# L1_attn of a four-layer decoder kernel: the rotary low-rank attention moved to the 32-row-tile, transposed form of the other self-attentions

**Trace summary.** One profiled execution on the slowest core, in us unless ns is written; L12 is line 12 of the kernel. 1 busy time (PEld: TensorE's weight loads), 2 busy tenths in 40 slices (PEclk: granted clock), 3 DMA queues, 4 the chain that ended last, 5 costly groups with the idle time before them and its releaser, 6 DMA issues. The chain is left out here.

```text
span 489.9 us, 6261 instructions; the slowest of 8 cores (480.2 to 489.9 us)
## 1 busy us (share of the span) xinstructions
PE 345.0 (70%) x2150; PEld 235.7 (48%) x2150; DVE 217.7 (44%) x713; ACT 132.6 (27%) x287; POOL 87.2 (18%) x106
## 2 busy tenths in 40 slices
PE   1799988782164889448388655879957865775796
PEld 1577765561133557233224234668842443343585
DVE  4946677458647530347662316322237233205000
ACT  2256645640000123110114023212113421123441
POOL 1511121000422000000100400056402003000492
PEclk9999999555557999858579795889979976675899
DMA  7920000000000000394000000196062000000200
GB/s 195 310 100 2 1 1 2 0 1 1 0 0 1 1 0 1 102 326 173 1 0 1 0 2 0 31 202 118 0 233 111 1 1 2 0 0 1 86 1 11
DMA packets 11504, 24.76 MB, mean 51 GB/s; under 512 B 968, under 2 KB 8400, under 8 KB 10320
## 3 DMA queue, kind: packets, MB, share of 16 engines
q1 hardware_dynamic: 11472, 24.36, 16.8%
HBM read 24.15 MB, written 0.20 MB: 50 GB/s over the span
## 5 line engine op out<-in xcount | busy, mean ns | idle before, releaser
L1791 PE MATMUL psum<-L_ffn_hT,experts_L_ffn 128*128 128x256 f32 x192 | 52.4, 420 | 2.3 <-DVE L_ffn_hidden L1865 2.0
L1791 PEld LDWEIGHTS psum<-L_ffn_hT,experts_L_ffn 128*128 128x128 f32 x192 | 40.2, 213 | 10.6 <-issue 3.8
L1779 PE MATMUL psum<-L_ffn_hidden,experts_L_ffn 128*128 128x256 f32 x128 | 32.2, 391 | 5.1 <-POOL L_ffn_hidden L1743 2.6
L130 DVE TENSOR_TENSOR x<-x,psum 128x256 f32<-128x256 f32 (+1 forms) x9 | 4.8, 538 | 55.9 <-PE psum L1814 42.0
L1779 PEld LDWEIGHTS psum<-L_ffn_hidden,experts_L_ffn 128*128 128x128 f32 x128 | 24.7, 195 | 9.4 <-POOL L_ffn_hidden L1743 3.1
L1737 POOL TENSOR_TENSOR L_ffn_hidden<-L_ffn_hidden,L_ffn_spread 128x512 f32<-128x512 f32 x16 | 20.0, 1266 | 34.4 <-DMA L_ffn_spread<-scratch 25.6
L1865 DVE TENSOR_TENSOR L_ffn_hidden<-L_ffn_gate,psum 128x512 f32<-128x512 f32 x17 | 11.7, 687 | 32.2 <-ACT L_ffn_gate L1827 32.0
L1743 POOL TENSOR_TENSOR L_ffn_hidden<-L_ffn_hidden,L_ffn_spread 128x512 f32<-128x512 f32 x16 | 19.7, 1265 | 16.1 <-DMA L_ffn_spread<-scratch 14.8
L1827 ACT ACTIVATE L_ffn_gate<-psum 128x512 f32<-128x512 f32 x17 | 10.2, 597 | 37.5 <-PE psum L1791 37.5
L577 DVE TENSOR_TENSOR l0a_sT<-psum,w_consts 128x1024 f32<-128x1024 f32 x16 | 18.8, 1217 | 2.7 <-PE psum L288 2.7
L1832 ACT ACTIVATE L_ffn_hidden<-psum,w_L_ffn 128x256 f32<-128x256 f32 x32 | 13.4, 471 | 15.8 <-PE psum L1791 15.8
(11 more groups left out here) (493 smaller groups left out, 759.5 us busy)
## 6 DMA issues: line engine op xcount, KB each, us to landing
experts_L_ffn<-in_L_ffn_experts SPq DMA_DIRECT2D x4, 1536.0 KB, 17.3
L_ffn_spread<-scratch SPq DMA_DIRECT2D x8, 512.0 KB, 10.5
experts_L_ffn<-in_L_ffn_experts SPq DMA_DIRECT2D x4, 1024.0 KB, 8.6
x<-in_x SPq DMA_DIRECT2D x4, 256.0 KB, 5.9
experts_L_ffn<-in_L_ffn_experts SPq DMA_DIRECT2D x4, 256.0 KB, 3.9
L_ffn_spread<-scratch SPq DMA_DIRECT2D x1, 1024.0 KB, 5.8
w_L_attn<-in_L_attn SPq DMA_DIRECT2D x1, 896.0 KB, 8.8
w_L_xattn<-in_L_xattn SPq DMA_DIRECT2D x1, 833.0 KB, 15.3
```

Of the source, the lines that this page charges most:

```text
L1779: last = pe.matmul(y_ps, piece(n, j, parts - 1), hidden[:, n % RING, j, :], start=not started, stop=(n == steps - 1 and j == PAIR - 1))
L1791: last = pe.matmul(up_ps(n, i)[:, j * S:(j + 1) * S], piece(n, j, i), hT[:], start=True, stop=True)
```

**Timings so far.**

| | us |
|---|---|
| time, median of 3 runs (lowest to highest) | 492.93 (492.47 to 493.55) |
| time of the profiled execution | 491.23 |
| its span, on the slowest of the 8 cores | 489.9 |
| spans of the 8 cores | 480.2 to 489.9 |
| busy in that span: PE / PEld / DVE / ACT / POOL | 345.0 / 235.7 / 217.7 / 132.6 / 87.2 |
| mean granted TensorE clock of the cores | 0.803 to 0.829 |

**Task.**

```python
B, T = (2, 256)      # heads 16, KV_RANK 32, Q_RANK 64, ROPE_DIM 32, EPS 1e-6
def _apply_rope(x, cos, sin):
    d2 = x.shape[-1] // 2
    x1, x2 = (x[..., :d2], x[..., d2:])
    rot = jnp.concatenate([-x2, x1], axis=-1)
    return x * cos[None, None, :, :] + rot * sin[None, None, :, :]
...
    kv_c = x @ W_kv
    kv_c = kv_c * jax.lax.rsqrt(jnp.mean(kv_c * kv_c, axis=-1, keepdims=True) + EPS) * g_kv
    q_c = x @ W_q
...
    k_content = heads(kv_c @ W_kdec, HEAD_DIM)
    v = heads(kv_c @ W_vdec, HEAD_DIM)
    q_content = heads(q_c @ W_qdec, HEAD_DIM)
    k_rope = heads(x @ W_krope, ROPE_DIM)
    q_rope = heads(q_c @ W_qrope, ROPE_DIM)
...
    q_rope = _apply_rope(q_rope, cos, sin)
    k_rope = _apply_rope(k_rope, cos, sin)
    q = jnp.concatenate([q_content, q_rope], axis=-1)
    k = jnp.concatenate([k_content, k_rope], axis=-1)
    scale = 1.0 / jnp.sqrt(jnp.float32(q.shape[-1]))
    scores = jnp.einsum('bhqd,bhkd->bhqk', q, k) * scale
    causal = jnp.tril(jnp.ones((Tx, Tx), dtype=bool))
    scores = jnp.where(causal[None, None], scores, jnp.float32(-jnp.inf))
    attn = jax.nn.softmax(scores, axis=-1)
    out = jnp.einsum('bhqk,bhkd->bhqd', attn, v)
    out = out.transpose(0, 2, 1, 3).reshape(Bx, Tx, N_HEAD * HEAD_DIM)
    return out @ W_o
```

**Patch.** L1_attn now runs `head_attention` with a new branch, `latent`. The normalised, transposed input is projected to the low-rank queries (twice, on partitions 0 to 63 and 64 to 127) and to the low-rank keys and values. ScalarE squares the latter with a running sum, VectorE takes the inverse root, and ScalarE scales the 32 columns of each token by it before a transpose; the gain g_kv is folded into the up-projection. The rotary channels of queries and keys are made transposed, as four tiles of 128 rows (four heads of 32 channels each), once with the weights and once with their halves swapped; VectorE multiplies the two by cosine and signed sine tables (four operations on 128x1024 elements), and VectorE and GpSimd add them. Each of the six score turns (three for the maxima, three for the exponentials) gets 16 more matmuls, 32 rows by 128 columns, that add the rotary part to the content part. The function `self_attention`, its projections and the constant `of_head` are gone. The weights of L1_attn are 2,721 columns wide instead of 1,792.

```diff
--- before.py
+++ after.py
-def self_attention(nc, net, name, Projections, finish, finish_steps, before=None):
...
-def head_attention(nc, net, name, rows, pair_rope=False):
+RANK_Q, RANK_KV, ROPE, RANK_EPS = 64, 32, 32, 1e-6
+
+
+def head_attention(nc, net, name, rows, pair_rope=False, latent=False):
 
     NARROW, WIDE = slice(0, P), slice(P, S)
     w = net.weights[name]
     ident, ident_bf = net.ident, net.ident_bf
     of_lane, ones_bf = net.of_lane, net.ones_bf
-    scale = D8 ** -0.5
+    scale = (D8 + (ROPE if latent else 0)) ** -0.5
     ps = net.psum
-    A, Z = ps[:, 0:4, :], ps[:, 4:8, :]
     with layer(nc, net, name) as (sem, sb):
...
+        elif latent:
+            low, low_sq = sb("low", [P, S]), sb("low_sq", [P, T, RANK_KV])
+            kv, kvT = sb("kv", [P, T, RANK_KV]), sb("kvT", [RANK_KV, S])
+            power, power_root, power_tmp = sb("power", [P, T]), sb("power_root", [P, T]), sb("power_tmp", [P, T])
+            Wkv = sb("Wkv", [RANK_KV, 2 * P])
+            turned, across = sb("turned", [P, 2, 4, S]), sb("across", [P, 2, 4, S])
+            q_rope, k_rope = sb("q_rope", [P, 4, S]), sb("k_rope", [P, 4, S])
...
         else:
             q_w, k_w, v_w = w["Wq"], w["Wk"], w["Wv"]
...
         hT_ps, q_ps, k_ps, v_ps = ps[:, 4, 0:S], ps[:, 5, :], ps[:, 6, :], ps[:, 7, 0:T * P]
+        if latent:
+            hT_ps, q_ps, k_ps, v_ps = ps[:, 6, 0:S], ps[:, 0, :], ps[:, 2, :], ps[:, 3, 0:T * P]
+            kv_ps, low_ps, kvT_ps = ps[:, 5, 0:T * RANK_KV], ps[:, 7, 0:S], ps[0:RANK_KV, 1, 0:S]
+            rope_ps = tuple(tuple(ps[:, at:at + 2, :].rearrange("p a (g s) -> p (a g) s", s=S) for at in banks) for banks in ((0, 2), (6, 4)))
         mT_ps = ps[:, 7, :].bitcast(BF16)[:, 0:4 * P]
         out_ps = (ps[:, 1, :], ps[:, 0, :])
         rows_ps = (ps[:, 3, :], ps[:, 2, :])
...
         with nc.Block(no_gpsimd_drain=True) as block:
             @block.gpsimd
             def _(pool):
+                if latent:
+                    pool.wait_ge(turned_ready, 2)
+                    pool.tensor_tensor(k_rope[:], turned[:, 0], across[:, 0], ALU.add).then_inc(roped, 1)
                 pool.wait_ge(q_ready, 1)
                 pool.tensor_tensor(qz[:], qT[:].unsqueeze(1).to_broadcast([P, 4, S]), of_lane.unsqueeze(2).to_broadcast([P, 4, S]),
                                    ALU.mult).then_inc(qz_ready, 1)
...
                         for i in range(4):
                             pe.matmul(ps[:, bank + i, :], ident_bf, net.late_keys[:], start=True, stop=False)
                     for i in range(4):
-                        last = pe.matmul(ps[:, bank + i, :], qT[lane(i), queries], kz[lane(i), :, keys], start=not masked, stop=True)
+                        last = pe.matmul(ps[:, bank + i, :], qT[lane(i), queries], kz[lane(i), :, keys], start=not masked, stop=not latent)
+                    if latent:
+                        pe.wait_ge(roped, 2)
+                        for c in range(4):
+                            for i in range(4):
+                                last = pe.matmul(ps[:, bank + i, c * P:(c + 1) * P], q_rope[lane(i), c, queries], k_rope[lane(i), c, keys],
+                                                 start=False, stop=(c == 3))
                     last.then_inc(s1_psum, 1)
 
                 def maxima(t):
...
                             pe.matmul(ps[:, bank + i, :], ident_bf, net.early_queries[:], start=True, stop=False)
                     for i in range(4):
                         pe.matmul(ps[:, bank + i, :], kT[lane(i), keys], qz[lane(i), :, queries], start=not masked, stop=False)
+                    if latent:
+                        for c in range(4):
+                            for i in range(4):
+                                pe.matmul(ps[:, bank + i, c * P:(c + 1) * P], k_rope[lane(i), c, keys], q_rope[lane(i), c, queries],
+                                          start=False, stop=False)
                     pe.wait_ge(mz_ready, 2 - t)
                     for i in range(4):
                         last = pe.matmul(ps[:, bank + i, :], ones_bf[lane(i), :], mz[lane(i), t, :], start=False, stop=True)
...
                     last = pe.transpose(hT_ps[:, t * P:(t + 1) * P], h[:, t, :], ident)
                 last.then_inc(hT_psum, 1)
                 pe.wait_ge(hT_ready, 1)
...
+                if latent:
+                    for t in range(T):
+                        last = pe.matmul(kv_ps[:, t * RANK_KV:(t + 1) * RANK_KV], hT[:, t * P:(t + 1) * P], w["Wkv_low"], start=True, stop=True)
+                    last.then_inc(kv_psum, 1)
+                    pe.matmul(low_ps, w["Wq_low"], hT[:], start=True, stop=True).then_inc(low_psum, 1)
+                    for n, weight in enumerate(("Wk_rope", "Wk_across")):
+                        for g in range(4):
+                            last = pe.matmul(rope_ps[0][n][:, g, :], w[weight][:, g * P:(g + 1) * P], hT[:], start=True, stop=True)
+                        last.then_inc(rope_psum, 1)
+                    pe.wait_ge(low_ready, 1)
+                    for g in range(4):
+                        if g == 2:
+                            pe.wait_ge(kv_ready, T)
+                        for n in range(2):
+                            half = slice(n * RANK_Q, (n + 1) * RANK_Q)
+                            last = pe.matmul(rope_ps[1][n][:, g, :], w["Wq_rope"][half, g * P:(g + 1) * P], low[half, :], start=True, stop=True)
+                    last.then_inc(rope_psum, 1)
+                    pe.wait_ge(turned_ready, 1)
+                    pe.matmul(q_ps[:, 0:S], w["Wq_up"], low[0:RANK_Q, :], start=True, stop=True).then_inc(q_psum, 1)
+                    for t in range(T):
+                        last = pe.transpose(kvT_ps[:, t * P:(t + 1) * P], kv[:, t, :], ident)
+                    last.then_inc(kvT_psum, 1)
+                    pe.wait_ge(kvT_ready, 1)
+                    pe.wait_ge(turned_ready, 2)
+                    pe.matmul(k_ps[:, 0:S], Wkv[:, 0:P], kvT[:], start=True, stop=True).then_inc(k_psum, 1)
+                    for t in range(T):
+                        last = pe.matmul(v_ps[:, t * P:(t + 1) * P], kvT[:, t * P:(t + 1) * P], Wkv[:, P:2 * P], start=True, stop=True)
+                    last.then_inc(v_psum, 1)
+                    pe.wait_ge(v_ready, 1)
...
                 pe.wait_ge(q_ready, 1)
                 pe.wait_ge(kz_ready, 4)
                 scores(0, WIDE, NARROW, False)
                 pe.wait_ge(v_ready, 1)
+                if latent:
+                    pe.wait_ge(turned_ready, 4)
                 scores(4, WIDE, WIDE, True)
                 pe.wait_ge(s1_read, 1)
                 scores(0, NARROW, NARROW, True)
...
                     act.activation(W[:].rearrange("p n d -> p (n d)"), w["projections"], ACT.Copy, scale=w["norm1_w"]).then_inc(scaled, 1)
                 act.wait_ge(hT_psum, 1)
                 act.copy(hT[:], hT_ps).then_inc(hT_ready, 1)
+                if latent:
+                    act.wait_ge(kv_psum, 1)
+                    for t in range(T):
+                        act.activation(low_sq[:, t, :], kv_ps[:, t * RANK_KV:(t + 1) * RANK_KV], ACT.Square,
+                                       accum_out=power[:, t:t + 1]).then_inc(squared, 1)
+                    act.wait_ge(low_psum, 1)
+                    act.copy(low[:], low_ps).then_inc(low_ready, 1)
+                    act.wait_ge(net.loaded[name], 16)
+                    act.activation(Wkv[:], w["Wkv_up"], ACT.Copy, scale=w["g_kv"]).then_inc(scaled, 1)
+                    act.wait_ge(root_step, 1 + ROOT_STEPS)
+                    for t in range(T):
+                        act.activation(kv[:, t, :], kv_ps[:, t * RANK_KV:(t + 1) * RANK_KV], ACT.Copy, scale=power_root[:, t:t + 1]).then_inc(kv_ready, 1)
+                    act.wait_ge(kvT_psum, 1)
+                    act.wait_ge(scaled, 1)
+                    act.copy(kvT[:], kvT_ps).then_inc(kvT_ready, 1)
                 if not pair_rope:
                     act.wait_ge(k_psum, 1)
                     act.copy(kT[:], k_ps[:, 0:S]).then_inc(k_ready, 1)
...
                         dve.tensor_tensor(out[:], turned[:, n, :], across[:, n, :], ALU.add).then_inc(ready, 1)
                     own.close()
                 else:
+                    if latent:
+                        own = Steps(dve, root_step, 0, 1 + ROOT_STEPS)
+                        dve.wait_ge(squared, T)
+                        own.done(dve.tensor_scalar(power[:], power[:], 1.0 / RANK_KV, RANK_EPS, ALU.mult, ALU.add))
+                        own.settle()
+                        inverse_root(own, power[:], power_root[:], power_tmp[:])
+                        own.close()
+                        for n in range(2):
+                            for at, (table, out) in enumerate((("cosT", turned), ("sinT", across))):
+                                dve.wait_ge(rope_psum, 3 if n else 1 + at)
```

(62 more changed lines are left out.)

396 lines of the change are left out of this document (1 added, 395 removed).

**Forecast.** Stages run one after another, so the chain inside L1_attn was taken as the bound: 34 + 11 + 7 = 52 us instead of 75, a gain of 23, so 493 - 23 = 470 us, range 463 to 477.

**Effect.** Faster: a run takes 5.7% less time than it did.

| | before | after |
|---|---|---|
| time, median of 4 runs (us) | 492.7 (492.14 to 493.55) | 465.31 (464.06 to 465.73) |
| ratio to before, 95% interval | | 0.9434 (0.9412 to 0.9457) |
| time of the profiled execution / its span | 491.23 / 489.9 | 464.06 / 462.5 |
| L1_attn, layernorm to the next layernorm, on the slowest core | 75.03 | 47.99 |
| the same on all 8 cores | 73.9 to 75.9 | 47.5 to 48.8 |

A forecast was written before the change was run, and what follows sets the result against it.

The forecast's parts named there:

- The step that took L2_attn as the base: L1_attn's chain, layernorm to layernorm: without rotary parts it takes 34.0 us as in L2_attn, instead of 75.0; additions paid on top.
- The step on the projections: L1_attn, first projection to first score matmul: low-rank projections, rotary matmuls, VectorE products and copies take 16 us instead of 4.9, +11.
- the rotary part of the score turns: L1_attn's six score turns: 16 added matmuls each, counted by columns, the first turns partly slow, add about 7 us.
- the forecast of 52 us: Whole L1_attn stage after the change: 34 + 11 + 7 = 52 us instead of 75, a gain of 23.
- The strongest way to be slower: Score turns: 96 small groups don't overlap, TensorE stays slow; 48 us instead of 7, kernel 511 us; any slowdown 0.03.

**Why the prediction was right, and where its sum was off.**

The main cause of the measured outcome is that L1_attn became 27.0 us shorter, from 75.03 to 47.99 us on the slowest core, in a kernel whose stages run one after another; the whole went from 492.7 to 465.3 us. 14.4 us of it lie ahead of the first score matmul, where TensorE no longer has to turn queries and keys round (7.5 us of the 14.4); 10.6 us in the score turns, where four 32-row tiles of TensorE now work side by side (without that, the six turns took 50.4 us instead of 20.9); and 2.0 us behind them.

The step that took L2_attn as the base held. The prediction said that the same chain without rotary parts takes 34.0 us, and that the rest of the stage would be paid on top. Up to the first projection the changed L1_attn takes 4.01 us and L2_attn 4.01; from the output matmuls on 7.43 and 7.42.

The step on the projections held. It expected 16 us from first projection to first score, 11 more than L2_attn, and 15.64 were measured, 10.7 more; the key rotary matmuls took 5.5 of them, where 5 to 7 had been said. The old front was long partly because queries and keys had to be turned round: with the 32 transposes and their copies left out of the kernel before, the scores started 7.5 us sooner. That this gain isn't simply added to the total is seen there too: 4.6 us came back because the turns and outputs then ran partly at the slow clock, and the kernel was only 3.7 us faster. In the new form the front ends with 4.0 us in which TensorE waits for the masked keys, and the first turn pays the slow clock in the same way, which the base from L2_attn already held. Another 1.8 us are read from the two timelines: the two normalising operations of VectorE took 2.40 us beside GpSimd's clearing of a buffer, and 0.60 us in the new form, where GpSimd clears nothing (before, before, after):

```profile
128.93 3.51 POOL L2371 MEMSET L_attn_tok<- 128x4096 f32 x1 [48.66 <-SPq L768]
130.19 2.40 DVE L122 TENSOR_SCALAR L_attn_h<-x,moments,rstd 128x128 f32<-128x128 f32 x2
127.37 0.60 DVE L972 TENSOR_SCALAR L_attn_h<-x,moments,rstd 128x128 f32<-128x128 f32 x2
```

That the remaining 5 us or so of the front's gain come from rotating in the transposed layout was not tried by itself; nor was the clearing.

The step that was mis-sized is the rotary part of the score turns. It was put at 7 us, from the columns of its matmuls; it cost 3.2 us beside L2_attn and 3.0 us by leaving it out (stage 45.0 us instead of 48.0, the kernel 462.5 us; 3.7 us in the stage as a mean over the eight cores). That is the 4 us between the forecast of 52 us and the stage's 48.0, and nearly all of the difference between 470 and 465.3. So the total came within 5 us, but this term was twice too large: the prediction counted its columns as if all of them lay on the path.

The own time of the six sets is about 6.3 us (1.89 at the slow clock and five times 0.88). Where the other 3.3 us went can be read from the run that leaves the sets out. In the three exponential turns nothing hides: at the full clock they took 6.7 us without the sets (cores 1, 4 and 5) and 9.4 us with them, 2.7 more. On the other five cores the turns without them stood at 0.79 of the full clock and took 8.3 us, so about 1.6 us of the sets' time is made good by the clock. In the maxima turns the sets cost 11.49 - 9.61 = 1.9 us of their own 3.65, at nearly the same clock (0.83 and 0.81): the other 1.8 us fall for the most part into waits of TensorE (2.6 us without the sets, 1.4 us with them), as VectorE reduces the second turn's maxima while the third turn's matmuls run. Where the slow stretch falls differs from core to core, so the clock's part is 1.1 to 1.6 us. With every rotary matmul issued twice the second sets cost 4.5 us in the turns on a core whose front had nearly the same clock (0.68 and 0.67), 0.88 us each in the exponential turns.

The strongest way to be slower had been that the small matmuls of the four tiles don't overlap. They do, and the overlap carries the gain. With the score matmuls of the changed kernel on all 128 rows instead of a 32-row tile each, in the same number and order, the stage took 77.9 us on a core at 0.96 of the clock, 29.9 more than after the change and slightly more than before it; with only the rotary matmuls on full rows it took 64.0 us and the kernel 479.2 us. The arithmetic is one of columns: in the old form each of the two passes (maxima, exponentials) sent 6,144 f32 columns over the whole array, since the content and rotary channels of a head were contracted at once. In the new form a pass has three turns of 4,096 columns, twice as many, but four tiles share the time, which makes 3,072. The Trainium skill says in TensorEngine Tiling (Array Packing), under Key Properties, that different tiles can run their weight loads and matmuls in parallel. The traces agree: 32 instructions of 128 columns took 1.07 us over four tiles and 3.84 us on full rows.

The danger was real in another form. With the matmuls of one tile issued together, one tile after another, the kernel took 526.0 us, 60.7 more than after the change. All six score turns stood at 0.50 of the clock and took 82.3 us instead of 20.9. At the full clock they would have taken about 41 us (an estimate, half of 82.3), so by this about 20 us of the loss are overlap and 41 us the clock. The forecast of 511 us for this case had the slow clock in it, but counted only the rotary matmuls; the content matmuls lose their overlap as well.

**What to carry to other kernels.**

When a stage is rebuilt in a form that another stage of the same kernel has, take that stage's windows as the base and price only what is added. For matmuls that contract over 32 rows, count columns divided by the tiles that really alternate in the queue, and loop over the tiles innermost; the same instructions in the other order cost 60.7 us here. Work added to turns that wait a little costs less than its own time, and work removed ahead of them gives back less: neither the 7 us that were counted nor the 7.5 us that the transposes held arrived in full. And compare cores whose clock rose at the same point: with every rotary matmul issued twice, the six turns took 26.6 us on a core whose clock had risen early in the front, and 25.4 us on one where it rose later.

**What the runs showed of the hardware that was not expected.**

TensorE can be busy and stay at the slow clock. With 32-row tiles one after another it was busy for 39.55 of 40.65 us in the maxima turns and for 40.43 of 41.68 us in the exponential turns, and the granted clock was 0.50, 1.2 GHz, in all of it; with the same tiles side by side the matmuls of the second turn already ran at the full clock (1.14 us for four of 512 columns, 2.09 us in the first turn), and with full rows the six turns ran at 0.96 on core 2. The Trainium skill, in TensorE: Matmul & The Clock Gate, under What's actually happening, says that the gate is set by how busy the engine has been recently. For this form of work that is not enough to go by, and the measurement decides: what differed between the three runs was how many rows of the array worked at a time. That this is what the clock goes by was not tested further.

With the score matmuls on all 128 rows, the clock fell to a third level on six of the eight cores: 0.81 from 155 to 200 us on cores 0 and 1 and on all four cores of the other die, 4 to 7, while cores 2 and 3, on the die of cores 0 and 1, had 1.00 (core 1, three windows within its turns; then core 2, one window within its turns):

```profile
155.00:160.00 5.00, 5.00 (x25) 3.50 (x24) 0.00 (x0) 0.00 (x0) 0.00 (x0) 0.81 0.00 0
160.00:180.00 20.00, 19.23 (x95) 13.68 (x95) 6.40 (x11) 0.59 (x1) 0.00 (x0) 0.81 0.00 1
180.00:200.00 20.00, 19.48 (x95) 12.61 (x94) 0.42 (x1) 3.88 (x4) 0.00 (x0) 0.81 0.00 0
```

```profile
155.00:196.00 41.00, 39.28 (x227) 27.59 (x229) 9.12 (x13) 4.46 (x5) 0.00 (x0) 1.00 0.00 0
```

Four 512-column matmuls of one turn took 4.38 us on core 1 and 3.60 us on cores 2 and 3. The Trainium skill, in TensorE: Matmul & The Clock Gate, Part 1, tells of a peak-current limiter that takes a whole die to 13/16 of the clock, which is 0.81, once three of its cores run dense matmuls. The level agrees, and so does the die of cores 4 to 7. The other die doesn't: only two of its cores were at 0.81, and the other two kept the full clock through the same stretch. No run here shows what trips it, and since the kernel before also varied on that occasion (492.9 to 504.2 us), it isn't shown that the full rows brought it about.
